# Routed feed-forward behind a sparse adjacency: logits from transposes of x1, two experts rounded straight into their slots, loads reordered

## The edit

- The order of the matrices becomes experts 2 to 7 and then 0 and 1. The first 18 are stored to DRAM as before; the last six are rounded straight into the slots of experts 0 and 1 and are neither stored nor loaded again. The last three share one weight sum and one scale instruction, and so do pairs before them.
- Loads: x and ctx in another order, the first weights ahead of the last x; all 24 matrices run in one round over the three staging buffers. The first scale is made on VectorE before the last statistics; wide constants are made on GpSimd.
- x1 is transposed during the adjacency (of the batch before) and multiplied with the router's weights, whose means over the hidden axis have been taken off; the logits are scaled by LN2's inverse root later. `h` is not made any more. VectorE takes the largest and smallest x1 of each row, from which the quantising scale follows.
- ScalarE quantises rows to int16 from x1 with one scale and one bias, behind the router's exponentials; VectorE clips them.
- The rows are stored from SyncE's queue; two buffers of row scales instead of one. Loops over batches are unrolled.

```diff
-            for b in range(B):
+            load_ctx(0)
+            load_ctx(1)
+            load_x(0)
+            load_x(1)
+            load_ctx(2)
+            load_ctx(3)
+            load_weights(0)
+            load_x(2)
+            load_weights(1)
+            load_x(3)
+            for n in range(2, NW):
+                load_weights(n)
...
+        sequence = [(e, m) for e in list(range(FIRST_KEPT, E)) + list(range(FIRST_KEPT)) for m in range(MATS)]
+        together = [(n,) for n in range(STAGES * COUNTS + 1)] + [(13, 14), (15, 16), (17, 18), (19, 20), (21, 22, 23)]
...
+        def rounded_int(n):
+            return w_out[n % STAGES][:, :] if n < KEPT else slot_of_matrix(*sequence[n]).bitcast(I16)
...
+            for n in range(KEPT):
+                s = n % STAGES
+                pool.wait_ge(s_clipped[s], n // STAGES + 1)
+                pool.dma_start(w_dram[n, :, :], w_out[s][:, :].bitcast(BF16)).then_inc(s_kept[s], 16)
...
# TensorE
+            def transposes(i):
+                into = bank[(1, 6)[i % 2]]
+                pe.wait_ge(s_x1, i + 1)
+                if i >= 2:
+                    pe.wait_ge(s_x1T_copied, i - 1)
                 for k in range(KH):
+                    last = nc.tensor.transpose(into[:, k * P:(k + 1) * P], x_all[:, i, k * P:(k + 1) * P],
+                                               ident_f[:, :])
+                last.then_inc(s_x1T, 1)
+            def logits(i):
+                pe.wait_ge(s_x1T_copied, i + 1)
                 for k in range(KH):
+                    last = nc.tensor.matmul(logit_bank[:, i * E:(i + 1) * E], x1T[i % 2][:, k, :], router_c[:, k, :],
                                             start=(k == 0), stop=(k == KH - 1))
...
+            for b in range(1, B):
+                weight_sums(group(13 + 2 * b))
                 for t in range(RT):
+                    x_term(b, t)
+                    transposes(RT * (b - 1) + t)
                     if t:
+                        logits(RT * (b - 1) + t - 1)
+                logits(RT * b - 1)
+                adjacency_term(b)
...
# ScalarE
             for j in range(COUNTS):
-                three(STAGES * j, j)
+                rounded(STAGES * j)
+                for n in range(STAGES * j + 2, STAGES * j + 5):
+                    magnitude(n)
...
+            for b in range(1, B):
+                act.wait_ge(s_x1p, RT * b)
+                sigmoids(b)
+                x1_rows(b - 1)
+                rounded(14 + 2 * b)
+                magnitude(15 + 2 * b)
+                magnitude(16 + 2 * b)
+            nc.scalar.activation(g_rest_exp[:, :], g_sig[:, :], ACT.Exp)
+            x1_rows(B - 1)
+            magnitude(23)
             act.wait_ge(s_rmax, 1)
             nc.scalar.activation(rt[:, 2, :, :], rt[:, 1, :, :], ACT.Exp).then_inc(s_exp, 1)
+            act.wait_ge(s_ln2, 1)
+            act.wait_ge(s_logits, TT)
+            for i in range(TT):
+                nc.scalar.activation(xq_i[:, i, 0:H], x_all[:, i, :], ACT.Identity, bias=q_bias[:, i:i + 1],
+                                     scale=q_scale[:, i:i + 1]).then_inc(s_quant, 1)
+            for n in together[group(21)]:
+                rounded(n)
...
# VectorE
+            x_stats(3)
+            weight_scales(0)
+            sim_stats(3)
...
-                k = STAGES * j
-                count({0: lambda: weight_scale(k),
-                       TT // 2 + 1: lambda: (weight_scale(k + 1), rounded(k + 1, 1, j), clip(1, j)),
-                       TT - 3: lambda: clip(0, j),
-                       TT - 1: lambda: (weight_scale(k + 2), rounded(k + 2, 2, j), clip(2, j))})
+                n = STAGES * j
+                count({0: lambda: (weight_scales(n + 1), rounded(n + 1)),
+                       5: lambda: (clip(n + 1), clip(n)),
+                       8: lambda: (weight_scales(n + 2), rounded(n + 2)),
+                       12: lambda: clip(n + 2),
+                       TT - 1: lambda: weight_scales(n + 3)})
...
+            for b in range(1, B):
                 chain.restart()
+                thresholds(b)
+                weight_scales(group(13 + 2 * b))
+                adjacency(b)
+                rounded(13 + 2 * b)
+                x1_stats(b - 1)
+                x1_ends(b - 1)
+                clip(13 + 2 * b)
+                if b < B - 1:
+                    row_scales(b + 1)
+                clip(14 + 2 * b)
...
+            def x1_ends(b):
+                tiles = slice(RT * b, RT * b + RT)
+                chain.note(V.tensor_reduce(x1_max[:, tiles], x_all[:, tiles, :], AX.X, ALU.max))
+                chain.note(V.tensor_reduce(x1_min[:, tiles], x_all[:, tiles, :], AX.X, ALU.min))
...
+            chain(V.tensor_scalar(hm[:, 1, :], hm[:, 0, :], EPS, 1.0 / 127.0, ALU.max, ALU.mult))
+            chain(V.reciprocal(hm[:, 2, :], hm[:, 1, :]))
+            chain(V.tensor_tensor(q_scale[:, :], hm[:, 2, :], a_ln2, ALU.mult))
+            chain(V.scalar_tensor_tensor(q_bias[:, :], mean[:, 0, :], -1.0, q_scale[:, :], ALU.mult, ALU.mult))
...
+            chain(V.tensor_tensor(rt[:, 0, :, :], logits, wide(a_ln2), ALU.mult))
...
+            for b in range(B):
+                dve.wait_ge(s_quant, RT * b + RT)
+                tiles = slice(RT * b, RT * b + RT)
+                chain.note(V.tensor_scalar(xq[:, tiles, 0:H], xq_i[:, tiles, 0:H], 127.0, -128.0, ALU.min, ALU.max))
             chain.settle()
             V.engine_nop().then_inc(s_rows_made, 1)
```

More of the change, by code:

```diff
@@ L195, in build @@
         xq = xq_f.bitcast(BF16)
[L196 to L202, removed]
+        xq_i = xq_f.bitcast(I16)
+        x1T = [v.rearrange("p (k n) -> p k n", k=KH) for v in q_sb]
+        rt = w_out[0][:, 0:2 * 14 * TT * E].bitcast(F32).rearrange("p (n t e) -> p n t e", n=14, t=TT)
         assert 2 * TT * N <= stage_at
@@ L206, in build @@
         below = ctx_sb
-        diag = k_sb[0].rearrange("p (t n) -> p t n", t=RT)
+        diag = [v.rearrange("p (t n) -> p t n", t=RT) for v in k_sb]
         used[0] = 0
@@ L307, in build, with group, slot_of_matrix, rounded_bf16 @@
         s_added = sem("expert_rows_added")
[L311 to L331, removed]
+        act_starts = [s_y_copied, s_y_copied]
+        pe_starts = [s_y]
+        KEPT = (E - FIRST_KEPT) * MATS
+        sequence = [(e, m) for e in list(range(FIRST_KEPT, E)) + list(range(FIRST_KEPT)) for m in range(MATS)]
+        together = [(n,) for n in range(STAGES * COUNTS + 1)] + [(13, 14), (15, 16), (17, 18), (19, 20), (21, 22, 23)]
+        assert sum(together, ()) == tuple(range(NW)) and KEPT == 18
+        def group(n):
+            return next(g for g, members in enumerate(together) if n in members)
+        def slot_of_matrix(e, m):
+            o = ((e % EXPERTS_IN) * MATS + m) * WLEN
+            return slot_w[:, o:o + WLEN]
+        def rounded_int(n):
+            return w_out[n % STAGES][:, :] if n < KEPT else slot_of_matrix(*sequence[n]).bitcast(I16)
+        def rounded_bf16(n):
+            return w_out[n % STAGES][:, :].bitcast(BF16) if n < KEPT else slot_of_matrix(*sequence[n])
+        def target_free(eng, n):
+            if STAGES <= n < KEPT:
+                eng.wait_ge(s_kept[n % STAGES], 16 * (n // STAGES))
+            if n >= KEPT:
+                e, m = sequence[n]
+                last = (e * MATS + m) * RT
+                if last < TT:
+                    eng.wait_ge(s_adj, last + RT)
         block = ctx.enter_context(nc.Block())
@@ L352, in load_weights @@
             def load_weights(n):
[L353 to L357, removed]
+                (e, m), s = sequence[n], n % STAGES
+                if n >= STAGES:
+                    sp.wait_ge(s_w8[s], n // STAGES)
                 sp.dma_start(stage[s], weights_dram[m][e]).then_inc(s_w_in[s], 16)
@@ L502, in _, with weight_sums @@
             logit_bank, rank_bank = bank[0], bank[1]
-            def weight_sum(k, sums, into=bank[7], col=0):
-                pe.wait_ge(s_abs, 1 + sums)
-                nc.tensor.matmul(into[:, col:col + 1], ones_f[:, :], abs_part[:, bass.ds(k, 1)],
+            nc.tensor.matmul(bank[6][:, 0:KH * E], ones_f[:, :], router_sb[:, :, :].rearrange("p k e -> p (k e)"),
+                             start=True, stop=True).then_inc(s_router_sum, 1)
+            def weight_sums(g):
+                first, last = together[g][0], together[g][-1]
+                pe.wait_ge(s_abs, last + 1)
+                if g:
+                    pe.wait_ge(s_wscale, g)
+                nc.tensor.matmul(bank[7][:, 0:last + 1 - first], ones_f[:, :], abs_part[:, first:last + 1],
                                  start=True, stop=True).then_inc(s_wsum, 1)
-            with pe.Fori(0, B // 2) as b2:
+            for pair in range(B // 2):
                 for u in range(2):
                     q_bank, k_bank = bank[2 * u], bank[2 * u + 1]
-                    pe.wait_ge(s_ctx_in[u], 16 * b2 + 16)
+                    pe.wait_ge(s_ctx_in[u], 16 * pair + 16)
```

(192 more changed lines are left out.)

314 lines of the change are left out of this document (120 added, 194 removed).

## The program it belongs to

```python
# x <- x + adjacency(ctx, layernorm(x))
Q, K = h @ Wq.T, h @ Wk.T                        # 4 heads, summed over
sim = einsum('bhnd,bhmd->bnm', Q, K) / (sqrt(d) * H)
threshold = top_k(sim, int(512 * 0.3))[..., -1:]
A = sigmoid(sim) * (sim >= threshold)
A = (A + swapaxes(A, -1, -2)) * 0.5
x = x + (1 - gamma) * layernorm(x) + gamma * A   # called x1 below

# x <- x + ffn(layernorm(x)), weights and activations quantised
def weight_quant(w):
    scale = 1.0 / max(mean(abs(w)), EPS)
    return clip(round(w * scale), -1, 1) / scale
def activation_quant(x):
    scale = 127.0 / max(max(abs(x), axis=-1), EPS)
    return clip(round(x * scale), -128, 127) / scale
h = layernorm(x)
probs = softmax(h @ router_w.T)
top_w, top_i = top_k(probs, 2); top_w /= sum(top_w)
for e in range(8):
    act = bitlinear(h, up[e]) * square(relu(bitlinear(h, gate[e])))
    out += combine[:, e] * bitlinear(act, down[e])
x = x + out
```

## Where the time went without the edit

| | before |
|---|---|
| median of 3 runs | 571.03 us |
| profiled execution | 574.43 us, span 572.6 us |
| mean granted clock of TensorE | 0.811 |
| busy over the span | PE 64%, DVE 77%, ACT 64%, POOL 24% |
| 20 to 60 us | DVE 37.26 of 40 us, ACT 25.75, DMA share 0.70, 280 GB/s |
| 60 to 100 us | DVE 37.12 of 40 us, ACT 24.13, DMA share 1.00, 402 GB/s |
| 180 to 220 us (adjacency) | DVE 34.07 of 40 us, ACT 30.92, PE 23.46, DMA share 0.87 |
| 260 to 280 us (LN2, logits) | PE 17.48 of 20 us, DVE 12.49, ACT 10.20, DMA share 0.14 |
| 280 to 300 us (routing) | PE 4.23 of 20 us, DVE 16.21, ACT 18.66 |
| 340 to 572 us (experts) | PE 210.24 of 232 us, clock 0.97 |

### Profiler output for the unedited kernel

The page is one execution under the profiler, slowest core; times in us unless marked ns, Lnnn a source line. Parts: engine busy times, 40 slices in busy tenths (PEclk is TensorE's granted clock), DMA queues, the critical chain, the costliest instruction groups (busy, mean ns, idle before and its releaser), DMA issues. The chain is left out here.

```text
span 572.6 us, 8327 instructions
## 1 busy us (share of the span) xinstructions
PE 367.7 (64%) x1982; PEld 198.9 (35%) x1982; DVE 439.5 (77%) x1072; ACT 365.4 (64%) x441; POOL 136.1 (24%) x126
## 2 busy tenths in 40 slices
PE   5910000100909458288535899989999999999970
PEld 2300000100505135155333455534444455554530
DVE  3899989987557979656786788858788888888850
ACT  2665656763675875744793777748677777787740
POOL 3000100100101011000024234435354545445222
PEclk9975555555867698678855999989999999999987
DMA  6955999999395988993044995756777453453422
GB/s 208 392 246 207 388 402 417 427 425 373 118 395 203 391 311 334 403 411 150 1 150 144 388 371 133 196 135 92 203 230 180 72 84 60 81 84 58 55 38 37
DMA packets 25141, 128.70 MB, mean 225 GB/s; under 512 B 3152, under 2 KB 3408, under 8 KB 16912
## 3 DMA queue, kind: packets, MB, share of 16 engines
q1 hardware_dynamic: 11328, 80.89, 36.8%
q0 software_dynamic: 11664, 43.14, 28.6%
q10 hardware_dynamic: 2112, 4.19, 2.0%
HBM read 86.10 MB, written 42.12 MB: 224 GB/s over the span
## 5 line engine op out<-in xcount | busy, mean ns | idle before, releaser
L643 PE MATMUL bank<-arena_w,arena 128*128 x624 | 144.4, 385 | 3.4 <-DVE arena L1258 1.7
L707 ACT ACTIVATE w_junk<-arena_w 128x4096 int8<-128x4096 f32 x24 | 86.7, 3613 | 56.6 <-DMA arena_w<-downT_in 25.3
L479 POOL DMA_INDIRECT out<-arena,tile_tokens x39 | 67.3, 1726 | 129.2 <-DMA out<-arena,tile_tokens 102.3
L643 PEld LDWEIGHTS bank<-arena_w,arena 128*128 128x128 bf16 x624 | 60.4, 99 | 71.4 <-issue 9.2
L1258 DVE TENSOR_TENSOR arena<-bank,arena 128x512 f32<-128x512 f32 x78 | 53.6, 687 | 28.8 <-ACT arena L821 28.5
L663 PE MATMUL bank<-arena_w,arena 128*128 x312 | 75.1, 385 | 0.5 <-issue 0.5
L507 PE MATMUL bank<-abs_part,ones_f 128*128 (+1 forms) x48 | 11.9, 317 | 96.3 <-ACT w_junk L707 79.6
L455 POOL DMA_DIRECT2D rounded_weights<-w_out x24 | 19.0, 796 | 228.5 <-DVE w_out L947 228.5
L817 ACT ACTIVATE arena<-bank 128x512 f32<-128x512 f32 x78 | 46.6, 597 | 35.2 <-PE bank L643 35.2
L821 ACT ACTIVATE arena<-arena 128x512 f32<-128x512 f32 x78 | 49.2, 631 | 2.5
L471 POOL DMA_INDIRECT arena<-token_rows,tile_tokens x39 | 42.4, 1086 | 35.0 <-DVEq L1230 14.7
(11 more groups left out here) (208 smaller groups left out, 582.4 us busy)
## 6 DMA issues: line engine op xcount, KB each, us to landing
rounded_weights<-w_out POOLq DMA_DIRECT2D x24, 1024.0 KB, 11.5
arena_w<-gateT_in SPq DMA_DIRECT2D x8, 2048.0 KB, 9.5
arena_w<-upT_in SPq DMA_DIRECT2D x8, 2048.0 KB, 10.8
arena_w<-downT_in SPq DMA_DIRECT2D x8, 2048.0 KB, 12.0
arena_w<-rounded_weights SPq DMA_DIRECT2D x16, 1024.0 KB, 8.1
arena_w<-rounded_weights SPq DMA_DIRECT2D x16, 512.0 KB, 8.1
arena<-x_in SPq DMA_DIRECT2D x4, 1024.0 KB, 7.7
out<-arena ACTq DMA_DIRECT2D x4, 1024.0 KB, 8.6
```

The costliest lines, as they stand in the source:

```text
L479: pool.indirect_dma_start(sums[:, :], bass.IndirectOffsetOnAxis(ap=tile_tokens[:, i:i + 1], axis=0), y_sb[i % 2], None, compute_op=ALU.add ...
L643: last = nc.tensor.matmul(bank[2 * hf + m][:, :], xT[par][:, k, :], slot_w[:, bass.ds(at + (m * WLEN + k * I + hf * 512), 512)], start=(k ...
L707: nc.scalar.activation(into, stage[s], ACT.Abs, accum_out=abs_part[:, bass.ds(k, 1)]).then_inc(s_abs, 1)
```

## Forecast, written ahead of the run

The prediction took the kernel as a row of stages waiting for one another, with LN2 the large term. Net LN2 and quantising, loads and adjacency: 571 - 30 - 10 + 8 = 539 us, between 528 and 552 us.

## Timing with the edit

The kernel now needs 4.8% less time.

The changed kernel took 548.52 us (median of 4 runs, 541.59 to 555.14) against 570.87 us; the ratio is 0.9521, with a 95% interval of 0.9441 to 0.9602. Measured once more, six runs had a median of 549.18 us and a ratio of 0.9626 (0.9570 to 0.9682). About 22 us of 571 are gone. The forecast was 539 us (528 to 552).

What follows compares the result with a forecast made beforehand.

Steps and rivals of the forecast that it cites:

- the direction: Whole kernel: faster by over 1%, chance 0.95; within 1% 0.03, slower 0.02.
- The large term, LN2: Stretch from last x1 to routing: routing would start about 13 us behind it instead of 50, 37 us less.
- statistics and roots: LN2, work staying behind the last x1: about 7 us.
- the extremes of one batch: LN2, behind the last x1: two reductions for largest and smallest x1, about 4.9 us.
- eight small operations: LN2, behind the last x1: 1.7 us in all.
- The cost of quantising ahead of the ranks: Routing: sixteen activations, 0.72 us each, between exponentials and VectorE's ranks, end some 7 us later than the choices.
- Earlier loads, 10 us: Ahead of the first sigmoids: earlier loads and an earlier first scale bring those forward by about 10 us.
- The adjacency, 8 us: Adjacency: extremes, transposes and logits lengthen a batch from 21.3 to 23.5 to 24.5 us, 8 us in all.

## Looking back

### Why the forecast of the direction and size held, and which terms missed

**Main cause.** The kernel became 22 us faster because the routing no longer waits for a chain of transposes and logits behind the last x1. That stretch fell from 50.2 to 11.4 us. With the logits of all sixteen tiles put behind the adjacency again and the folded LN2 kept, the stretch was 39.1 us, VectorE waited 27.7 us for TensorE's logits in it, and the kernel took 566.35 us instead of 548.5 to 549.2. So, taken off in this order, 27.7 of the 38.8 us come from doing twelve tiles' logits beside the adjacency, and 11.1 us from not making the normalised copy and the transposed logits. The 11.1 us are small for what was left out: TensorE was granted a clock of 0.50 in the stretch of 39.1 us and 0.83 in that of 50.2 us. The fold was not undone by itself.

**The large term, LN2: right.** The forecast had 37 us less and measured 38.8. It was built from what must stay behind the last x1: statistics and roots (forecast 7 us, measured 5.1), the extremes of one batch (4.9 and 4.5) and eight small operations (1.7 and 1.7). The forecast ones add up to 13.6 us, taken as 13; the stretch took 11.4 us. That the last batch's logits would hide under this held too, although TensorE had a granted clock of 0.50 from 242 to 253 us: it ended them at 248.6 us, and VectorE takes them up at 253.11 us, 0.1 us behind the last of its small operations.

**The cost of quantising ahead of the ranks: right in kind, somewhat high.** Forecast 7 us, measured 5.4 us. The sixteen activations take 11.37 us, and VectorE's last clip, at 265.70 us, waits 2.13 us for them. That the ranks and slots behind took 2.2 us less was not foreseen.

**Earlier loads, 10 us: wrong.** The step said that because a magnitude waited 7.35 us for its load ahead of the first sigmoids, earlier loads and an earlier first scale would bring the adjacency forward by 10 us. The waits did go, and the first rounding came at 39.42 instead of 44.62 us. The first mask came 0.9 us earlier in one trace of the changed kernel and 0.9 us later in another. The waits were ScalarE's; the stage ends with VectorE's counting, rounding, clipping and thresholds, and VectorE was busy for 84.0 of the 90 us from 43 to 133 us, before as well as after. At the end of the stage VectorE had only 3.5 us of waiting for the first sigmoids to lose, and its first count even started 2.3 us later (43.57 to 45.89 us). With half of the bytes of twelve matrices left out the first mask came a mere 4.0 to 5.8 us earlier, and with the old order of loads the kernel took 549.12 us against 549.18. The busy share of the transfers, 1.00 from 60 to 100 us, did not make them the limit. One late load did hold VectorE up, but in the adjacency, where the forecast did not look: in the kernel before a magnitude waited 8.11 us for its matrix, and VectorE waited 7.70 us for that magnitude's sum, ahead of the second batch's thresholds. In the changed kernel the load is hardly earlier (the magnitude starts at 159.59 instead of 159.91 us), but the thresholds stand ahead of the wait in VectorE's program, and 1.81 us of it are left. That is read from the rows; the order was not put back by itself.

**The adjacency, 8 us: too small, and in the wrong place.** The step said that three batches would each be 2 to 3 us longer. Between masks two of them were: 24.7 and 24.5 us instead of 22.2 and 21.7; the first was 7.2 us shorter, as VectorE's wait for a weight sum in it was 1.8 us instead of 7.7, so the fourth mask came 1.9 us sooner behind the first than before. The cost came behind the fourth mask: 28.1 us to the last x1 instead of 13.2. Two things stand there in program order. TensorE's rows in the changed kernel, the fourth adjacency term and the idle time behind it:

```profile
226.10 1.10 PE L564 MATMUL bank<-arena,g_ident 128*128 128x512 f32 x2
...
238.28 1.97 PE L577 MATMUL bank<-ident_f,arena 128*128 128x128 f32 x8 [4.93 <-ACT arena L760]
```

- ScalarE summed the magnitudes of two matrices, 7.5 us, ahead of x1 values whose sums TensorE had begun to finish at about 228 us. With these two put behind, the last x1 came 22.2 and 22.5 us behind the fourth mask in two traces instead of 28.1 and 28.0, and side by side the kernel took 542.56 us instead of 549.18, 6.6 us less. The work was the same; only where it stood changed. The forecast counted the load of each engine in a batch and not the order at the last one, where no next batch can take up the slack. A table load of 1.28 us stands at the same place; moving it was not tried. The Trainium skill, page ScalarE: Activation LUTs, section What ACT_TABLE_LOAD costs, has about 1283 ns for the load itself, and the trace agrees.
- TensorE does the transposes and logits of the third batch ahead of the fourth adjacency term: masks are done at 216.25 us, and the term starts at 226.10 us. With all transposes behind, but the magnitudes as they are, the last x1 came 20.5 us behind the fourth mask instead of 28.1. Moving only the third batch's was not tried, and neither were both edits together; their 5.4 to 5.9 us and 7.6 us would leave some 1.5 to 2 of the 15.0 us, an estimate that takes them to add up.

The two errors, 9 us too much for the loads and 5 us too little for the adjacency, add up; about 2 us each of quantising, LN2 and ranks went the other way. That leaves 23 us of gain instead of 32 and a time 9 us above the forecast, inside its range of 528 to 552 us. The direction held because the large term was right. That the time lies inside the range is partly luck: without the small misses the other way it would have come to about 553 us, an estimate from the two errors alone.

### What to carry to other kernels

Price a stage by the engine that ends it: a wait on another engine's line, or a full DMA share, is worth only what the ending engine itself waited. Where work is moved beside a stage, look at the last turn of the loop by itself: what stands ahead of the last result in each engine's program is on the path for most of its length, however well it was hidden in the turns before. Here moving two activations, 7.5 us in all, behind that result gave 6.6 us. Fold and overlap are separate gains; here undoing the overlap alone gave back 15 to 17 of 22 us. Take a second trace before a microsecond at one mark is read as an effect: in five traces of kernels that are the same up to there, the first mask lay between 145.52 and 149.33 us.

### What the hardware showed unexpectedly

- With all transposes and logits put behind the adjacency, TensorE, after an idle stretch of 10.27 us, was busy for 32.00 of 32 us from 240 to 272 us and stayed at a granted clock of 0.50 (1.2 GHz), while a tile's four transposes of 128 columns and eight matmuls of 8 columns followed one another at 2.45 us a tile. In the kernel before, from 240 to 280 us, with transposes and 128-column logits matmuls, it was busy for 34.27 of 40 us and had 0.83.
- The same transposes and logits of the last batch ran at either level of the clock. In the changed kernel TensorE had been idle for 4.93 us ahead of them, waiting for ScalarE's x1, and had 0.50 from 239 to 253 us. With the two magnitudes put behind the last x1 they followed the adjacency's matmuls without such a stretch, TensorE had 1.00 (2.4 GHz) from 230.5 to 236.5 us (busy for 5.68 of 6 us), and a tile took 1.28 us. The slower level cost the changed kernel nothing there, as its last logits ended 4.5 us ahead of the routing.
- The activation behind the table load of 1.28 us started 0.01 us behind its end, and the load 0.02 us behind the instruction ahead of it, so the load cost nothing but its own 1.28 us.
